# A seven-product scheme for the second half's output projection in a fused layer kernel, with some loads issued at other points

## The edit

The second half's output stage now takes two output tiles by 1024 tokens as one unit (16 units). The product with O is done by seven products of 16 matmuls each, and the product with Z by four plain groups of 8 matmuls in banks of their own. VectorE makes five sums of output weights per unit (those of the first unit within the last FFN steps) and, once, five operands out of the four quarters of O, in place or over the space of the FFN buffers; ScalarE stores O's blocks for two quarters with the opposite sign and copies four product banks per unit to SBUF; VectorE combines them with Z, bias and residual. The output weights are loaded in half tiles in the order in which the products free them, V2 and the residual go to other places, and stores are 256 KB each instead of 512 KB. The first half's output stage is as before.

Two loads move as well. The second half's first x tile, loaded during the first half's FFN, is asked for at steps 8 and 14 instead of 2 and 6, and the second part of later x tiles one chunk (four steps) later. In both halves, V1 tiles 2 and 3 are asked for after the first and the second gate chunk; before, tile 2 was asked for ahead of the FFN and tile 3 after the first gate chunk.

```diff
--- before.py
+++ after.py
@@ -47,10 +47,21 @@
 NV2, NX = 2, 3
+OSUM_STEPS = (334, 336, 338, 340, 342)
...
+NUO = DC // 2
+OBANK_OF = (0, 1, 0, 1, 2, 7, 8)
+OUT_OF = ((0, 0), (1, 0), (1, 1), (0, 1))
+OUSES = 9
@@ -358,6 +385,16 @@
         outs = over(140 * KB, "outs", [128, NX * T], F32)
         v2r = over(152 * KB, "v2r", [128, NV2 * RANK])
 
+        oq = over(64 * KB, "oq", [128, 4 * 16 * 512])
+        oop2 = over(128 * KB, "oop2", [128, 16 * 512])
+        oop34 = over(0, "oop34", [128, 2 * 16 * 512])
+        osum = over(144 * KB, "osum", [128, 5 * KH])
+        os_sb = over(32 * KB, "os_sb", [128, 4 * 512], F32)
+        ov2 = over(40 * KB, "ov2", [128, 4 * RANK])
+        oxr = over(48 * KB, "oxr", [128, 2 * T], F32)
+        ost = over(56 * KB, "ost", [128, 2 * T], F32)
         pb = ps(0, "pb", [128, NB * 512])
         pst = ps(0, "pst", [128, NB * 1024], BF16)
         psz = ps(0, "psz", [128, 3 * 512])
@@ -378,6 +415,26 @@
         def xop(p):
             return xq(XPOS[p])
 
+        def oquarter(q):
+            return oq[:, q * 8192:(q + 1) * 8192].rearrange("q (c s) -> q c s", c=16)
+        def oop(p):
+            if p == 2:
+                return oop2[:, :].rearrange("q (c s) -> q c s", c=16)
+            if p in (3, 4):
+                return oop34[:, (p - 3) * 8192:(p - 2) * 8192].rearrange("q (c s) -> q c s", c=16)
+            return oquarter({0: 0, 1: 1, 5: 2, 6: 3}[p])
+        def os_at(j):
+            return os_sb[:, 512 * j:512 * (j + 1)]
+        def ost_at(k):
+            t, c = OUT_OF[k]
+            return slice(T * t + 512 * c, T * t + 512 * (c + 1))
         def ssum(k):
             k %= NSUM
             return (ssum_a[:, KH * k:KH * (k + 1)] if k < 2
@@ -485,6 +542,30 @@
                 e.dma_start(u2r[:, o:o + RANK], u2_d[128 * c:128 * (c + 1), :]
                             ).then_inc(h.u2_ring.sem(c), 16)
 
+            def load_ov2(u):
+                h = HS[1]
+                if u >= 2:
+                    e.wait_ge(h.ozp_mm, 4 * (u - 1))
+                elif u == 0:
+                    e.wait_ge(h.z_ev, NZ * len(GROUPS))
+                for oc in (2 * u, 2 * u + 1):
+                    o = (oc % 4) * RANK
+                    e.dma_start(ov2[:, o:o + RANK], v2_d[128 * oc:128 * (oc + 1), :]
+                                ).then_inc(h.ov2_ring[oc % 4], 16)
+            def load_unit_o(u):
+                h = HS[1]
+                v = u - 2
+                e.wait_ge(h.osum_ok, 5 * (v + 1))
+                for oc, k, p in ((2 * u, 0, 2), (2 * u + 1, 1, 4), (2 * u, 1, 6),
+                                 (2 * u + 1, 0, 7)):
+                    e.wait_ge(h.o7_mm, NP * v + p)
+                    if p == 6:
+                        load_ov2(u)
+                    load_half(1, W_WO + oc, k, wo_d[128 * oc:128 * (oc + 1), :])
             def load_quarter(hf, c, up):
 
                 W = hf * W_ALL + W_V1 + c // 2
@@ -500,8 +581,8 @@
                 h = HS[hf]
                 c = t + 2 * NW
                 e.wait_ge(h.g_mm, t + 1)
-                if t == 0:
-                    load_w(hf, W_V1 + 3, v1_d[384:512, :])
+                if t < 2:
+                    load_w(hf, W_V1 + 2 + t, v1_d[128 * (2 + t):128 * (3 + t), :])
                 if c < IC:
                     load_quarter(hf, c, 0)
                 e.wait_ge(h.u_mm, t + 1)
@@ -538,9 +619,14 @@
                     load_w(hf, W_V1 + p, v1_d[128 * p:128 * (p + 1), :])
                 load_u2(hf, 0)
                 load_u2(hf, 1)
-                load_w(hf, W_V1 + 2, v1_d[256:384, :])
                 for t in range(IC):
                     load_beside(hf, t)
+                if hf:
+                    for u in range(2):
+                        load_ov2(u)
+                    for u in range(2, NUO):
+                        load_unit_o(u)
+                    continue
                 for oc in range(NV2, DC):
                     if oc >= NW:
                         load_w(hf, W_WO + oc, wo_d[128 * oc:128 * (oc + 1), :])
@@ -690,13 +776,12 @@
                 for k in range(STEPS):
                     if k == 12:
                         store_v(hf, NU - 1)
-                    if hf == 0 and k in (2, 6):
-                        e.wait_ge(h.dv_ok, 6 * NU)
-                        load_x(1, 0, xb_in, k // 4)
+                    if hf == 0 and k in (8, 14):
+                        load_x(1, 0, xb_in, (k - 8) // 6)
                     at = ln_step(hf, k // 4)
                     if at and k % 4 == 0:
                         en, step = at
-                        if step == 0 and en:
+                        if step == 1 and en:
                             load_x(1, en, xb_in, 1)
                     elif at and k % 4 == 2:
                         en, step = at
@@ -757,14 +842,52 @@
                 for oc in range(DC - NX, DC):
                     store(oc)
 
+            def output_strassen():
+                h = HS[1]
+                def load_res(u):
+                    if u:
+                        e.wait_ge(h.oz_ev, 4 * u)
+                    else:
+                        e.wait_ge(h.z_ev, NZ * len(GROUPS))
+                    for t in range(2):
+                        oc = 2 * u + t
+                        e.dma_start(oxr[:, T * t:T * (t + 1)],
+                                    xt_d[128 * oc:128 * (oc + 1), T:2 * T]
+                                    ).then_inc(h.oxr_in[t], 16)
+                def store(u, k):
+                    t, c = OUT_OF[k]
+                    oc = 2 * u + t
+                    e.wait_ge(h.od_ok, 6 * u + 3 + k)
+                    e.dma_start(out_d[128 * oc:128 * (oc + 1), T + 512 * c:T + 512 * (c + 1)],
+                                ost[:, ost_at(k)]).then_inc(h.ost_out[k], 16)
+                e.wait_ge(h.o_mm, NXV)
+                for x in (NXV - 2, NXV - 1):
+                    e.wait_ge(h.ao_ring.sem(x), h.ao_ring.landed(x))
+                for q, c, i in ((0, 0, 0), (3, 0, 1), (1, 1, 1), (2, 1, 0)):
+                    e.dma_start(oquarter(q),
+                                osp_d[1, 16 * c:16 * c + 16, :, 512 * i:512 * (i + 1)]
+                                .rearrange("c q s -> q c s")).then_inc(h.oq_in[q], 16)
+                load_res(0)
+                for u in range(NUO):
+                    if u + 1 < NUO:
+                        load_res(u + 1)
+                    for k in range(4):
+                        store(u, k)
+                for k in range(4):
+                    e.wait_ge(h.ost_out[k], 16 * NUO)
             norm_start()
             for hf in range(NH):
                 load_cs(hf)
                 projections(hf)
                 feed_forward(hf)
-                output(hf)
-            for oc in range(DC - NX, DC):
-                e.wait_ge(HS[1].out_ring.sem(oc), HS[1].out_ring.landed(oc))
+                if hf:
+                    output_strassen()
+                else:
+                    output(hf)
 
 
         def tensor_program(e):
@@ -990,11 +1113,86 @@
                                            start=False, stop=(r == RC - 1))
                         ins.then_inc(h.f_mm, 1)
 
+            def output_strassen():
+                h = HS[1]
+                def at(q):
+                    b = 512 * ((q + 3) % NB)
+                    return psf[:, b:b + 512]
+                def bank_free(q):
+                    if q < NB:
+                        if q < 5:
+                            e.wait_ge(h.act_ok, IC)
+                            e.wait_ge(h.o_ev, NXV)
+                        else:
+                            e.wait_ge(h.z_ev, NZ * len(GROUPS))
+                        return
+                    u, j = divmod(q - NB, OUSES)
+                    if j < 2:
+                        e.wait_ge(h.ocp_ok, 4 * u + 3 + j)
+                    elif j == 2:
+                        e.wait_ge(h.od_ok, 6 * u + 2)
+                    elif j < 7:
+                        e.wait_ge(h.oz_ev, 4 * u + j - 2)
+                    else:
+                        e.wait_ge(h.od_ok, 6 * u + 2 * (j - 5))
+                def part_o(u, p):
+                    q = OUSES * u + OBANK_OF[p]
+                    if p in (2, 3):
+                        e.wait_ge(h.ocp_ok, 4 * u + p - 1)
+                    else:
+                        bank_free(q)
+                    if u == 0:
+                        if p < 2:
+                            e.wait_ge(h.oq_in[p], 16)
+                        else:
+                            e.wait_ge(h.oop_ok, p - 1)
+                    if p < 5:
+                        e.wait_ge(h.osum_ok, 5 * u + p + 1)
+                        w = osum[:, KH * p:KH * (p + 1)]
+                    else:
+                        W = W_ALL + W_WO + 2 * u + p - 5
+                        e.wait_ge(w_ring.sem(W), w_landed(W))
+                        o = w_at(W) + (KH if p == 5 else 0)
+                        w = wr[:, o:o + KH]
+                    for ic in range(16):
```

(158 more changed lines are left out.)

## The program it belongs to

```python
def reference(x, wq, wk, wv, wo, U1, V1, U2, V2, b1, b2):    # x [8, 2048, 4096] f32
    xn = _layernorm(x, axis=-1)
    # attention: 16 heads of 256, rotary on the first 64 of each, causal softmax
    q, k, v = xn @ wq.T, xn @ wk.T, xn @ wv.T
    ...
    attn = softmax(mask(rope(q) @ rope(k).T) / sqrt(256)) @ v
    attn_out = attn @ wo.T
    # low-rank gated FFN: rank 1024, inner width 11008
    H = (xn @ U1) @ V1 + b1
    gate, up = H[..., :11008], H[..., 11008:]
    Z = (silu(gate) * up) @ U2
    return x + attn_out + (Z @ V2 + b2)
```

## Where the time went without the edit

| | before |
|---|---|
| median of 3 runs | 6091.27 us (6085.39 to 6093.38) |
| the profiled execution's own time | 6084.8 us |
| its span, slowest core | 6083.2 us (the 8 cores: 6055.4 to 6083.2 us) |
| PE busy | 5945.6 us, 98% of the span |
| DVE busy | 2977.8 us, 49% |
| ACT busy | 1541.3 us, 25% |
| mean granted TensorE clock | 0.991 |
| mean DMA rate | 133 GB/s |

### Profiler output for the unedited kernel

One profiled execution on the slowest core, in us unless ns is written; L12 is line 12 of the kernel. 1 busy time (PEld: TensorE's weight loads), 2 busy tenths in 40 slices (PEclk: granted clock), 3 DMA queues, 4 the chain that ended last, 5 costly groups with the idle time before them and its releaser, 6 DMA issues.

```text
span 6083.2 us, 81016 instructions; the slowest of 8 cores (6055.4 to 6083.2 us)
## 1 busy us (share of the span) xinstructions
PE 5945.6 (98%) x29120; PEld 2824.9 (46%) x29120; DVE 2977.8 (49%) x5029; ACT 1541.3 (25%) x1886; POOL 587.0 (10%) x1112
## 2 busy tenths in 40 slices
PE   5999999998999999999999999999999999999999
PEld 3444444444444444444444444444455555554444
DVE  7565556545555554100366555554566666652000
ACT  4111111114454442000011111111444444430000
POOL 0000000011111111000000000000111111110000
PEclk8999999999999999999999999999999999999999
DMA  7666666668999988677666666665988888875655
GB/s 174 118 115 117 117 115 116 116 104 159 148 148 157 152 147 169 135 163 140 125 115 117 118 115 116 116 117 99 155 143 142 144 144 139 139 138 136 139 134 113
DMA packets 718356, 808.20 MB, mean 133 GB/s; under 512 B 452496, under 2 KB 501776, under 8 KB 713360
## 3 DMA queue, kind: packets, MB, share of 16 engines
q0 software_dynamic: 159552, 437.33, 47.3%
q1 hardware_dynamic: 558416, 365.70, 26.4%
HBM read 1034.59 MB, written 109.05 MB: 188 GB/s over the span
## 4 chain that ended last, share of the span: by engine, by line
PE 92%; DMA 3%; SPq 2%; DVE 2%; issue 1%; ACT 1%; DVEq 1%; ACTq 0%
PE pb L833 41%; PE psf L977 15%; PE psz L941 9%; PE psu L914 9%; PE psg L914 8%; PE pso L878 4%; PE psf L987 4%; DMA ptb<-pn 2%; PE pss L855 2%; PE pss L860 2%; SPq L592 1%; DMA x_in<-x 0%; SPq L655 0%; DVE sfb L1143 0%; SPq L643 0%
## 5 line engine op out<-in xcount | busy, mean ns | idle before, releaser
L833 PE MATMUL pb<-xs,ssum_b 128*128 128x512 bf16 x5504 | 1211.1, 379 | 3.8 <-DVE ssum_b L1075 3.7
L977 PE MATMUL psf<-ot,wr 128*128 128x512 bf16 x4096 | 904.9, 379 | 0.0
L833 PEld LDWEIGHTS pb<-xs,ssum_b 128*128 128x128 bf16 x5504 | 538.3, 98 | 653.9 <-issue 5.2
L833 PE MATMUL pb<-xs,wr 128*128 128x512 bf16 x3328 | 735.4, 379 | 1.5 <-DVE xs L1043 0.8
L941 PE MATMUL psz<-act,u2r 128*128 128x512 bf16 x2752 | 708.0, 381 | 17.6 <-DVE zacc L1198 16.1
L1198 DVE TENSOR_TENSOR zacc<-zacc,psz 128x512 f32<-128x512 f32 x640 | 439.1, 686 | 494.8 <-PE psz L941 489.5
L914 PE MATMUL psu<-pT,wr 128*128 128x512 bf16 x2752 | 654.0, 381 | 0.0
L914 PE MATMUL psg<-pT,wr 128*128 128x512 bf16 x2752 | 649.5, 379 | 0.0
L833 PE MATMUL pb<-xs,ssum_a 128*128 128x512 bf16 x2816 | 627.3, 380 | 7.0 <-DVE xs L1025 5.5
L977 PEld LDWEIGHTS psf<-ot,wr 128*128 128x128 bf16 x4096 | 400.8, 98 | 483.3
L1343 ACT ACTIVATE s_sb<-pb 128x512 f32<-128x512 f32 x416 | 246.2, 592 | 1352.9 <-PE pb L833 1352.9
(11 more groups left out here) (68 smaller groups left out, 4862.6 us busy)
## 6 DMA issues: line engine op xcount, KB each, us to landing
wr<-wqkv POOLq DMA_DIRECT2D x384, 512.0 KB, 5.8
wr<-v POOLq DMA_DIRECT2D x312, 256.0 KB, 5.8
wr<-wo POOLq DMA_DIRECT2D x128, 512.0 KB, 12.1
u2r<-u POOLq DMA_DIRECT2D x172, 256.0 KB, 5.2
xres<-xt SPq DMA_DIRECT2D x64, 512.0 KB, 10.4
out<-outs SPq DMA_DIRECT2D x64, 512.0 KB, 6.6
x_in<-x SPq DMA_DIRECT2D x16, 1024.0 KB, 9.4
qsp<-stg SPq DMA_DIRECT2D x32, 512.0 KB, 5.1
```

Source lines behind the costliest of these rows:

```text
L833: ins = e.matmul(bank(q), w[:, 128 * ic:128 * (ic + 1)], xop(p)[:, ic, :], start=(ic == 0 and p not in (2, 3)), stop=(ic == 15), skip_grou ...
L977: e.matmul(psf[:, p:p + 512], wr[:, w_at(W) + 128 * ic:w_at(W) + 128 * (ic + 1)], otv[:, ic, 512 * tc:512 * (tc + 1)], start=(ic == 0), st ...
```

## Expected

TensorE was taken to bound the second half's output stage; 55 us for removed matmuls, less 3 us of exposed VectorE work, plus 5 us from moved loads, gave 57 us, so 6091 becomes 6034 us, range 6020 to 6052 us.

## On the chip

The edit saved 1.1% of the run time.

The changed kernel takes 6024.71 us (median of 5 runs) against 6093.38 us for the kernel before; the ratio is 0.989 with a 95% interval of 0.9873 to 0.9908, so it is faster by 0.9% to 1.3%. The forecast was 6034 us.

What follows compares the result with a forecast made beforehand.

Steps and rivals of the forecast that it cites:

- The removed matmuls: Second half's output stage: 144 matmuls per pair of output tiles instead of 160, 256 fewer over 16 units, saving 55 us.
- What was added stays beside TensorE: Second half's output stage: VectorE's added sums and block operations take 16 us per unit, beside TensorE's 31 us.
- The exposed operands of the first unit: Start of the new output stage: five operands of O at 4.4 us each, partly late for their products, cost 2 us.
- The longer end: End of the last output unit: two VectorE adds after the last product instead of one cost 1 us.
- The moved loads: First attention transposes of each half: later loads shorten waits of 16.1 and 10.4 us, gaining 5 us of the 26.
- the forecast's mechanism: First attention transposes wait while x, V1, Q and K are all being read; moving some reads later shortens the waits.
- The way to the other side: Output stage: late DMA queues make each unit wait some 4 us, 64 us in all, about 6098 us; chance of slower 0.03.

## Looking back

### Why the prediction was right in its main term and missed where the loads act

The main cause of the faster time is that the second half's output stage issues 2304 matmuls instead of 2560 at an unchanged pace: from its first to its last matmul it takes 497.5 us instead of 552.3 us on every core, 54.8 us less, and with the seven-product stage alone, all load moves taken back, it takes the same 497.5 us. What is left of the gain is small, of the size of the scatter between executions (see the fourth point), and comes from parting the two reads of each x tile in the first half's FFN stage. The medians differ by 68.7 us where 57 us were forecast, and part of that is scatter: beside the changed kernel the kernel before took 6085 to 6093 us, and in ten later runs 6074 to 6092 us, with a median of 6079 us.

- **The removed matmuls (forecast 55 us, measured 54.8 us).** The pace was taken from a stretch without gaps, 550 us over 2546 matmuls. The new stage has 1948 of them in 420 us, 0.216 us each at a granted clock of 1.00, which is the 2.4 GHz level, as in the stage before. The Trainium skill, page "TensorE: Matmul & The Clock Gate", section "Wait — 56ns, not 53.3ns?", gives 215.7 ns from one 512-column matmul to the next at full clock; the trace agrees.
- **What was added stays beside TensorE (forecast: 16 us of VectorE in each 31 us unit).** VectorE is busy 195 us in a stretch of 420 us, or 14.4 us per unit of 31.1 us, and TensorE is busy for all of it. The step held.
- **The exposed operands of the first unit (forecast 2 us, measured 0.2 to 0.5 us).** The five operands took 4.4 us each as in the projections; only the third one was late. The longer end, with two adds after the last product, was charged at 1 us and cost 0.5 us: from the last matmul to the end of the span it is 4.8 us instead of 4.2 us.
- **The moved loads (forecast 5 us): this step missed in place, and its size is not settled.** I had expected the gain in the first wait for attention transposes of each half, 16.1 and 10.4 us in the slowest core, because x, V1, Q and K are all read there. Those waits stayed or grew: averaged over the cores, 16.9 to 16.0 us in the first half and 10.4 to 13.4 us in the second. The gain was in the waits further on in the first half's FFN, 18.5 to 7.9 us, which the sum had left out; the stage shrank by 15.5 us and the second half's FFN grew by 3.1 us, 12.4 us net. But these are single executions. Averaged over the cores and over repeated runs, the changed kernel's span is 6003.2 us (3 runs) and that of the same kernel with all load moves taken back 6004.8 us (3 runs), 1.6 us apart with a standard error of 2.2 us; against the kernel before (6062.2 us, 10 runs, also measured at another time) it is 59.0 us less, of which the shorter output stage with its longer end accounts for 54.3 us. So the load moves are worth between nothing and some 12 us in the changed kernel. The forecast 5 us lies in that band by luck, as it was taken from waits that gave 0.9 us in one half and grew by 3.0 us in the other.
- **The price of a wait.** The forecast counted a wait as its idle time only. In long waits the granted clock fell to 0.50, the 1.2 GHz level, and rose only after TensorE had been at work again for some us: in the slowest core of the kernel before, behind the first wait of 16.1 us, matmuls ran at half pace for 5.6 us. In all eight kernels measured, the first half's FFN stage is 1029.0 to 1029.5 us plus TensorE's waits plus half of its busy time at that clock. Of the 15.5 us by which the stage shrank, 11.5 us are waits (36.7 to 25.2 us) and 3.7 us the clock (6.8 to 3.1 us).
- **What shortened the first half's FFN.** In the kernel before, the two 1 MB reads of an x tile were issued 1.3 us apart by SyncE, which also issues the attention's transposes; 12 us later one transpose held SyncE for 14.4 us. With only the second read of tiles 1 to 7 asked for one chunk later, the stage fell from 1072.9 to 1056.8 us, the later waits from 18.5 to 7.8 us, and the kernel by 0.26% (ratio 0.9974, 0.9955 to 0.9992). With both x edits the ratio was 0.9969 (0.9955 to 0.9982). By spans averaged over cores and repeated runs the later tiles gave 10.2 us, the first tile 4.4 us, and both together 14.0 us, with standard errors of 2.7, 1.9 and 1.6 us. The longest hold of SyncE by one transpose behind the x reads near 1620 us was 12.0 us before, mean of the 8 cores, and 5.8 us with the later tiles' reads parted. That the order of single packets in the DMA engines is how the reads delay the transposes is argued, not shown. The Trainium skill, page "DMA: Bandwidth & Descriptors", section "Queues, rings and completion order", says that each DMA engine takes turns among the queue rows that have work for it, a packet at a time, and that SyncE's transfers share one row; the hold of 14.4 us behind the x reads fits a shared row, but no run here tells it from other reasons.
- **Why the first waits did not shrink.** Two edits pull against each other there. Parting the reads of the first x tile alone took the first half's wait from 16.9 to 12.1 us, and with no x tile near it the wait was 8.5 us: the forecast's mechanism exists. Asking for V1 tiles 2 and 3 later brought their reads closer to where the transposes wait (on core 5 they were issued at 1354 and 1361 us instead of 1352 and 1354 us): that edit alone made it 19.1 us, and 13.5 us in the second half, with nothing gained (ratio 1.001, 0.9998 to 1.0023; mean span 4.2 us more, standard error 2.1 us). That the later reads are how it does so is argued from their place, not shown. I had counted "later" as relief for the waits without asking where on the timeline the loads land. Nor did the first x read move as the code suggests: SyncE was held by four transposes of V for some 21 us (from 1354 to 1375 us), so steps 2 and 8 both meant 1375 to 1376 us; only the second read moved, to 1401 us on the changed kernel's slowest core.
- **The way to the other side (late DMA queues in the output stage, 64 us) did not happen.** The DMA share at 5540 to 5960 us rose from 0.59 to 0.79, yet on the slowest core TensorE never waited for a weight, V2 or an output block, and VectorE waited 1.3 us for stores in 16 units.

What stays open: the first half's FFN stage differs by up to 37 us between the cores of one execution, and the mean span of a kernel is known to 1 or 2 us only. The parts measured on the kernel before (14.0 us gained by the x edits, 4.2 us lost by the V1 edit) would make about 10 us, give or take 3; between the changed kernel with and without its load edits only 1.6 us were found, give or take 2, in runs that were not made side by side. Whether that is chance, or the edits are worth less there, is not known. The remaining 8.5 us of the first wait was not taken apart, and the changed kernel with only its V1 edit taken back was not tried.

### What to carry to other kernels

Where an engine runs without gaps, count its instructions and take the pace from a full stretch: that term came out within 0.2 us of 55. Before crediting a moved transfer, find in the trace when the issuing queue really hands it out and what will wait beside its new place. Here two 1 MB reads issued back to back on the queue that also carries short, urgent transposes cost some 10 us more over seven tiles than the same reads one chunk apart. Price a long wait of TensorE with the time at the lower clock behind it, and compare single profiles only where the stage repeats from core to core.

### What the runs showed of the hardware

The issue of a transpose by SyncE is not short when the queue is loaded. It took 1.2 us in quiet stretches and, behind the pair of 1 MB reads near 1620 us, 8.0 to 15.0 us on the 8 cores of the kernel before. Reads of x are not the only thing that does this: before any of them was issued, the four transposes of V took 21 us together, the last of them 16.6 us. In all that time SyncE issued nothing else, so that the x reads of step 2 went out only at 1375 us.

TensorE's granted clock fell from 1.00 to 0.50 during waits of 16 us and stayed there for some us of the work behind them. Over the first half's FFN stage of the kernel before that is 13.6 us of busy time at 0.50, a loss of 6.8 us beside 36.7 us of waits.
